# Causal select on GpSimd in the attention, layer 2's gather inside layer 3's blocks, and a new order of layer 0's lookups and of the first loads

### What does this kernel compute?

```python
x = x + L0_attn(ln(x)) + L0_ffn(ln(x))
x = x + L1_attn(ln(x)) + L1_ffn(ln(x))
x = x + L2_attn(ln(x)) + L2_ffn(ln(x))
x = x + L3_attn(ln(x)) + L3_ffn(ln(x))
# x: 1 x 2048 x 512 (the batch and length written inside the parts are not used)
# L0_attn: q * cumsum(k * v) * sigmoid(g)
# L0_ffn:  silu(x @ lut[gate_idx].T) * (x @ lut[up_idx].T), then @ lut[down_idx].T; a table of 16, 1376 hidden
# L1_attn: causal softmax attention, 8 heads of 16, queries and keys rotated
# L2_attn: sequence length 1, so only the value and output projections are left
# L2_ffn:  top 4 of 64 experts for each token, capacity 128, plus two shared experts
#          out.at[tok].add(yb[eid, pos] * weight)
# L3_attn: causal softmax attention, 16 heads of 32, rotated
# L3_ffn:  causal attention, 16 query heads on one key head and one value head chosen per token
```

### What was edited?

In the attention of layers 1 and 3 the mask matmul on the transposed scores goes; GpSimd instead sets the masked exponentials to zero, two heads at a time, before the values are weighed. The mask matmul of the row maximum stays. Layer 1's transfers of finished heads, also issued by GpSimd, are issued for one head in each of four steps. The first keys are loaded in two parts, in a new order, with memsets moved between engines, and eight more row-maximum items run ahead of the first step. Layer 0 looks up 22 pieces in its attention part and 44 in its FFN, ring pieces first. The gather of layer 2 becomes a class that layer 3's blocks call: block 0's tiles before the first block, the tiles of block b+1 during block b.

```diff
-PIECES_DOWN = 2 * J0
-PIECES = PIECES_DOWN + 4 * J0
-PIECES_FIRST = PIECES_DOWN + 4 * (RING - 1)
+RING_FIRST = [("ring", j, n) for j in range(RING - 1) for n in range(4)]
+RING_THEN = [("ring", j, n) for j in range(RING - 1, J0) for n in range(4)]
+DOWN = [("down", j, n) for n in range(2) for j in range(J0)]
+PIECES_FIRST = 22
+ORDER = RING_FIRST + DOWN[:PIECES_FIRST - len(RING_FIRST)] + RING_THEN + DOWN[PIECES_FIRST - len(RING_FIRST):]
+PIECES = len(ORDER)
...
-    SHARE = (2, 2, 1, 2)
+    SHARE = (1, 1, 1, 2)
...
     def piece(j, b):
 
-        n = PIECES_FIRST + NB * j + b
-        return n if n < PIECES else None
+        return PIECES_FIRST + NB * j + b
...
-                pe.wait_ge(look.kept.sem, PIECES_DOWN + 4 * (j + 1))
+                pe.wait_ge(look.kept.sem, ORDER.index(("ring", j, 3)) + 1)
...
+                    pe.wait_ge(look.kept.sem, ORDER.index(("down", J0 - 1, oc // 2)) + 1)
...
-    per_step, done = [], turn_item[0] + 1
+    per_step, done = [], turn_item[0] + 1 + 2 * TPB
...
-        NREADY = 2 if whole else 3
+        NREADY = 1 if whole else 3
...
-                sp.wait_ge(ready.sem, NREADY)
+                if not whole:
+                    sp.wait_ge(ready.sem, NREADY)
+                fetch_keys_halves(0, slice(0, TB), kst_first)
+                fetch_queries(0)
+                fetch_keys(0, slice(0, TB), kf_first)
+                fetch_keys_halves(0, slice(TB, T))
+                fetch(1)
+                fetch_keys(0, slice(TB, T))
                 load(sp, core, finish.pairs)
-                fetch(0)
-                fetch(1)
...
-                        pe.wait_ge(kst_in[keys].sem, kst_loads(u, keys))
+                        if b == 0:
+                            pe.wait_ge(kst_first.sem, 64)
+                        else:
+                            pe.wait_ge(kst_in[keys].sem, kst_loads(u, keys))
...
-                def masks(s):
-
-                    u, qb, j = steps[s]
-                    if j < TPB * qb:
-                        return
-                    if s > 0:
-                        pe.wait_ge(exp_done.sem, 2 * s)
-                    at = span(s).start
-                    for g in range(G):
-                        pe.matmul(k.ps[:, g, at:at + P], k.ident_b[:, :], k.maskT_b[:, :],
-                                  start=True, stop=False, skip_group_check=True)
-
                 def score(s):
...
-                                      qf[at:at + K_S, slot, cols], start=not diagonal, stop=not whole,
+                                      qf[at:at + K_S, slot, cols], start=True, stop=not whole,
...
                     pe.wait_ge(exp_done.sem, 2 * s + 2)
+                    if s in diagonal_steps:
+                        pe.wait_ge(cut.sem, 2 * diagonal_steps.index(s) + 2)
...
-                finish.gpsimd(pool, o_raw, evacuated, NBLOCKS)
+                if not whole:
+                    pool.memset(qst[64:128, :, :, :], 0.0).then_inc(ready.sem, 1)
+                    pool.memset(kst[64:128, :, :, :], 0.0).then_inc(ready.sem, 1)
+                for s in range(NS):
+                    for pair in range(2 if s in diagonal_steps else 0):
+                        e = expT[:, s % 2, 2 * pair:2 * pair + 2, span(s).start:span(s).start + P]
+                        pool.wait_ge(exp_done.sem, 2 * s + pair + 1)
+                        pool.affine_select(out=e, in_=e, compare_op=ALU.is_ge, fill=0.0, base=0,
+                                           pattern=[[0, 2], [1, P]], channel_multiplier=-1).then_inc(cut.sem, 1)
+                    for g in range(G):
+                        if s - 1 - g in last_step:
+                            finish.gpsimd(pool, last_step.index(s - 1 - g), g, o_raw, evacuated)
+                for g in range(G):
+                    finish.gpsimd(pool, NBLOCKS - 1, g, o_raw, evacuated)
+                finish.close(pool, NBLOCKS)
...
-                dve.memset(kf[:, :, :], 1.0).then_inc(ready.sem, 1)
+                LATER = 3 if whole else 3 + G - 1
                 if whole:
                     dve.memset(ones_b[:, :], 1.0).then_inc(ready.sem, 1)
                 else:
-                    dve.memset(kst[64:128, :, :, :], 0.0).then_inc(ready.sem, 1)
-                    dve.memset(qst[64:128, :, :, :], 0.0).then_inc(ready.sem, 1)
+                    dve.memset(kf[:, :, :], 1.0).then_inc(ready.sem, 1)
...
-                        if s - 3 - part in last_step:
-                            finish.vector(dve, last_step.index(s - 3 - part), part, o_raw, evacuated)
+                        if s - LATER - part in last_step:
+                            finish.vector(dve, last_step.index(s - LATER - part), part, o_raw, evacuated)
...
+    def gpsimd(self, pool, b, g, o_raw, evacuated):
+        u, cols = b // NB, slice(b % NB * TB, (b % NB + 1) * TB)
+        at, to = 32 * g, 16 * (HEADS_AT_ONCE * u + g)
+        pool.wait_ge(evacuated.sem, b + 1)
+        pool.dma_start(self.o_c[to:to + 16, 0, cols], o_raw[at:at + 16, b % 2, 0, :])\
+            .then_inc(self.moved[b % 2].sem, 16)
+        pool.dma_start(self.s_c[to:to + 16, cols], o_raw[at + 16:at + 32, b % 2, 0, :])\
+            .then_inc(self.moved[b % 2].sem, 16)
...
-    with nc.Block() as block:
-        def add_back(dve, t):
-            dve.wait_ge(acc_turned.sem, t + 1)
-            xs = k.x[:, :, t * P:(t + 1) * P]
-            dve.tensor_tensor(xs, xs, k.ps[:, t % 2, :].rearrange("p (c n) -> p c n", c=C), ALU.add)\
-               .then_inc(added.sem, 1)
-
...
+    def fetch(self, pool, t):
+        if t >= 2:
+            pool.wait_ge(self.summed.sem, 4 * (t - 1))
+        for c in range(TOPK):
+            pool.indirect_dma_start(
+                out=self.res[:, t % 2, c, :], out_offset=None, in_=self.core.io["slots_y"],
+                in_offset=bass.IndirectOffsetOnAxis(ap=self.slot_out[:, c, t:t + 1], axis=0),
+                bounds_check=SLOTS - 1, oob_is_err=False).then_inc(self.fetched[t % 2].sem, 16)
+    def weigh(self, dve, t):
+        dve.wait_ge(self.fetched[t % 2].sem, 16 * TOPK * (t // 2 + 1))
+        if t >= 2:
+            dve.wait_ge(self.turned.sem, t - 1)
+        a = self.acc[:, t % 2, :]
+        dve.tensor_scalar(a, self.res[:, t % 2, 0, :], self.share[:, 0, t:t + 1], None, ALU.mult)\
+           .then_inc(self.summed.sem, 1)
+        for c in range(1, TOPK):
+            dve.wait_ge(self.summed.sem, 4 * t + c)
+            dve.scalar_tensor_tensor(a, self.res[:, t % 2, c, :], self.share[:, c, t:t + 1], a, ALU.mult, ALU.add)\
+               .then_inc(self.summed.sem, 1)
+    def turn(self, pe, t):
+        k = self.core
+        pe.wait_ge(self.summed.sem, 4 * (t + 1))
+        if t >= 2:
+            pe.wait_ge(self.added.sem, t - 1)
+        for c in range(C):
+            m = pe.transpose(k.ps[:, t % 2, c * P:(c + 1) * P], self.acc[:, t % 2, c * P:(c + 1) * P], k.ident[:, :])
+        m.then_inc(self.turned.sem, 1)
+    def add(self, dve, t):
+        k = self.core
+        dve.wait_ge(self.turned.sem, t + 1)
+        xs = k.x[:, :, t * P:(t + 1) * P]
+        dve.tensor_tensor(xs, xs, k.ps[:, t % 2, :].rearrange("p (c n) -> p c n", c=C), ALU.add)\
+           .then_inc(self.added.sem, 1)
+    def wait_added(self, eng, b):
+        eng.wait_ge(self.added.sem, TPB * (b + 1))
...
+    TURNS = ["k1", "v1", "k3", "f0"]
...
-                    if more and name == "f0":
+                    if more and name in TURNS:
+                        gather.turn(pe, TPB * (b + 1) + TURNS.index(name))
+                    if more and name == "f2":
                         norm.tensor_mean(pe, b + 1)
...
+                    if more and n in (3, 7):
+                        gather.weigh(dve, TPB * (b + 1) + n // 4)
...
+                    if more:
+                        gather.add(dve, TPB * (b + 1) + t)
+                        if t < 2:
+                            gather.weigh(dve, TPB * (b + 1) + 2 + t)
...
+            gather.weigh(dve, 0)
+            for i in range(TPB):
+                if i + 1 < TPB:
+                    gather.weigh(dve, i + 1)
+                gather.add(dve, i)
...
+            for i in range(TPB):
+                gather.fetch(pool, i)
             for b in range(NB):
+                gather.wait_added(pool, b)
                 norm.pool_x(pool, b)
                 norm.pool_squares(pool, b, b % 2)
+                if b + 1 < NB:
+                    for i in range(TPB):
+                        gather.fetch(pool, TPB * (b + 1) + i)
     grp.close()
```

More of the change, by code:

```diff
@@ L118, in __init__ @@
         self.ident_b = sb("ident_b", [P, P], BF16)
-        self.mask_b, self.maskT_b = sb("mask_b", [P, P], BF16), sb("maskT_b", [P, P], BF16)
+        self.mask_b = sb("mask_b", [P, P], BF16)
         self.mean_w = sb("mean_w", [P, P])
@@ L313, in _ @@
             dve.memset(k.eps[:, :], EPS).then_inc(k.stored.sem, 1)
-            dve.wait_ge(k.const.sem, 6)
+            dve.wait_ge(k.const.sem, 4)
```

(156 more changed lines are left out.)

7 lines of the change are left out of this document (2 added, 5 removed).

### What did one profiled run look like?

One profiled execution on the slowest core, in us unless ns is written; L12 is line 12 of the kernel. 1 busy time (PEld: TensorE's weight loads), 2 busy tenths in 40 slices (PEclk: granted clock), 3 DMA queues, 4 the chain that ended last, 5 costly groups with the idle time before them and its releaser, 6 DMA issues. The chain is left out here.

```text
span 4327.0 us, 50049 instructions
## 1 busy us (share of the span) xinstructions
PE 3925.2 (91%) x19748; PEld 1640.2 (38%) x19748; DVE 2066.0 (48%) x3984; ACT 1318.1 (30%) x1887; POOL 299.8 (7%) x336
## 2 busy tenths in 40 slices
PE   7999999799996997999987299978899999999998
PEld 3444444344442323444566144432233333333333
DVE  6765510222116744333122554546666666677661
ACT  5556600111111552111022022212334444444442
POOL 1100000000000111222000600000000000000000
PEclk8999999899997978999999599988999999999999
DMA  6010100200002202100498622232012010000001
GB/s 251 14 55 19 34 10 29 85 15 15 5 10 35 38 8 85 41 20 17 154 340 298 203 69 70 74 104 52 21 50 51 21 33 24 21 19 24 22 4 40
DMA packets 130910, 268.19 MB, mean 62 GB/s; under 512 B 19508, under 2 KB 62132, under 8 KB 128272
## 3 DMA queue, kind: packets, MB, share of 16 engines
q1 hardware_dynamic: 107024, 216.16, 15.6%
q0 software_dynamic: 12288, 28.21, 2.2%
q10 hardware_dynamic: 11392, 20.98, 1.3%
HBM read 181.57 MB, written 89.06 MB: 63 GB/s over the span
## 5 line engine op out<-in xcount | busy, mean ns | idle before, releaser
L1125 DVE TENSOR_REDUCE part_max<-ps 128x1 f32<-128x512 f32 (+2 forms) x1600 | 897.4, 603 | 481.8 <-PE ps L1018 475.1
L1106 ACT ACTIVATE expT<-ps 128x1024 f32<-128x1024 f32 (+3 forms) x800 | 673.0, 893 | 969.9 <-PE ps L1053 821.5
L1018 PE MATMUL ps<-kst,qst 128*128 128x512 bf16 (+4 forms) x1600 | 481.3, 363 | 41.5 <-DVE part_max L1125 39.4
L1047 PE MATMUL ps<-qf,kf 32*128 32x512 f32 (+6 forms) x3200 | 424.0, 600 | 21.4 <-ACT expT L1106 9.8
L283 PE MATMUL ps<-xn,wf 128*128 128x512 f32 x832 | 361.1, 596 | 10.7 <-DVE wf L1465 10.7
L283 PE MATMUL ps<-xn_all,w_ring 128*128 128x512 f32 (+1 forms) x704 | 303.9, 594 | 2.8 <-PEq L493 2.8
L1067 PE MATMUL ps<-expT,ones 128*32 128x512 f32 (+3 forms) x2560 | 293.3, 530 | 0.0
L416 ACT ACTIVATE cand<-bit,table,step 128x256 f32<-128x256 int32 x528 | 265.9, 588 | 30.2 <-DVE bit L432 30.2
L283 PE MATMUL ps<-xn_all,wa 128*128 128x512 f32 x512 | 230.9, 612 | 30.4 <-DVE qg L595 19.0
L1018 PEld LDWEIGHTS ps<-kst,qst 128*128 128x128 bf16 (+1 forms) x1600 | 134.5, 99 | 303.5 <-DVE part_max L1125 233.6
L283 PEld LDWEIGHTS ps<-xn,wf 128*128 128x128 f32 x832 | 158.8, 191 | 209.7 <-issue 198.7
(11 more groups left out here) (259 smaller groups left out, 4277.9 us busy)
## 6 DMA issues: line engine op xcount, KB each, us to landing
w_exp<-in_L_we SPq DMA_DIRECT2D x64, 768.0 KB, 5.3
slots_x<-zero SPq DMA_DIRECT2D x4, 4096.0 KB, 27.0
xe<-slots_x SPq DMA_DIRECT2D x64, 256.0 KB, 7.5
slots_y<-ye ACTq DMA_DIRECT2D x64, 256.0 KB, 6.6
qst<-q_p SPq DMA_DIRECT2D x128, 128.0 KB, 3.0
q_p<-halves SPq DMA_DIRECT2D x36, 256.0 KB, 2.8
idx<-in_L_idx SPq DMA_DIRECT2D x66, 128.0 KB, 2.0
wf<-in_L_wq SPq DMA_DIRECT2D x3, 2816.0 KB, 16.0
```

The lines of the kernel that those rows point to most:

```text
L1018: pe.matmul(k.ps[:, bank, 0:width], qst[0:K_M, b % 2, g, i * P:(i + 1) * P], kst[0:K_M, keys, 0 if quads[u].shared else g, c * TB:c * TB + ...
L1047: m = pe.matmul(k.ps[:, g, cols], kf[at:at + K_S, keys, j * P:(j + 1) * P], qf[at:at + K_S, slot, cols], start=not diagonal, stop=not whol ...
L1106: act.activation(expT[:, s % 2, heads, span(s)], k.ps[:, heads, span(s)], ACT.Exp, scale=scale).then_inc(exp_done.sem, 1)
L1125: dve.tensor_reduce(part_max[:, b % 2, TPB * g + i, c:c + 1], k.ps[:, bank, 0:width], X_AXIS, ALU.max).then_inc(max_emptied.sem, 1)
```

### What were the times without the change?

| What | Value |
|---|---|
| Time, median of 3 runs | 4328.42 us (4325.72 to 4328.96) |
| The profiled execution: time, span | 4328.69 us, 4327.0 us |
| PE (TensorE matmul) busy | 3925.2 us, 91% |
| DVE (VectorE) busy | 2066.0 us, 48% |
| ACT (ScalarE) busy | 1318.1 us, 30% |
| POOL (GpSimd) busy | 299.8 us, 7% |
| Granted TensorE clock, 1900 to 2250 us, 2250 to 2600 us, 2600 to 4250 us | 0.98, 0.81, 0.98 |
| DMA | 268.19 MB, mean 62 GB/s |

### What happened to the run time?

Faster: a run takes 1.7% less time than it did.

The changed kernel takes 4250.49 us (median of 4 runs, 4245.79 to 4257.9) against 4327.07 us before on the same chip: ratio 0.9825, 95% interval 0.9808 to 0.9842. It is 76.6 us faster, half of the 150 us forecast, and above the range of 4130 to 4240 us.

A forecast was written before the change was run, and what follows sets the result against it. TensorE, busy for 91% of the span, was taken to bound the kernel nearly everywhere. Gains of 50, 50, 25 and 15 us sum to 140, with some 10 more from the clock: 4328 less 150 is 4178 us, between 4130 and 4240.

The forecast's parts named there:

- Gather, forecast 50 us: Layer 2's gather, about 101 us of transposes and waiting: a quarter stays exposed, some 30 us; 50 us counted gained.
- Masks, forecast 50 us: Attention of layers 1 and 3: 640 transposed mask matmuls, 64.4 us of TensorE, go; 50 us counted gained after the select.
- allowance of 16 us for the select: 160 diagonal steps: GpSimd's selects, estimated at 0.5 us for two heads, mostly hidden; 0.1 us a step allowed.
- 10 us of gain from a better clock: Whole kernel: fewer holes in TensorE's work keep the granted clock up, some 10 us more gained.
- Lead-ins, forecast 25 us: Starts of both attentions, 52.7 us of waits: a quarter of the keys suffices, layer 3 skips a memset; 25 us gained.
- Layer 0, forecast 15 us: Layer 0's attention part: eight lookups leave VectorE, for which TensorE waited 19.0 us; the FFN has room; 15 us gained.

### Why was the prediction half right?

The direction was right and the size was not: 76.6 us gained of 150 us. The main cause of the gain is the gather's overlap with layer 3's blocks: with the gather put back ahead of them the kernel took 4295.56 us against 4250.49 us, 45.1 us more. With the masks put back on TensorE, and without the select on GpSimd, it took 15.9 us more. The lead-ins, the stretches ahead of the two attentions in which TensorE mostly waits for the first loads, are 15.3 us shorter in the profile after; no run tried them alone. These figures come from different pairs of executions and need not add up exactly.

**Gather, forecast 50 us: right in its mechanism.** The step was to lay 12 of the 16 tiles under layer 3's blocks. TensorE's wait for the gather fell from 83.6 to 39.1 us. The added work of VectorE and GpSimd cost few stalls: the blocks went from 355.0 to 376.2 us, and TensorE was busy for 17.3 of the 21.2 us more, 7.3 us of it with the transposes of the 12 tiles. The granted clock there was 0.97 instead of 1.00; an estimate from that, 352.7 us of busy time at the lower clock, gives the other 10 us. What the forecast left out is that the first tile came 9.4 us later (a wait of 24.0 instead of 14.6 us), most likely since layer 3's weight loads now go out beside the first gathers, where they were issued some 100 us later before; against the kernel before, the stretch from the last expert to the end of the blocks gave 40 us.

**Masks, forecast 50 us, measured 16: the largest miss.** The failing step took the row of the 640 mask matmuls on the transposed scores, 64.4 us busy with a mean of 225 ns, for time that TensorE would get back. 640 times 225 ns is 144 us, so the row itself showed that these matmuls overlap. Four masks in their place, before and then after (start us, length, instruction):

```profile
...
3560.61 0.38 PE L1018 MATMUL ps<-kst,qst 128*128 128x512 bf16 x1
...
3560.83 0.39 PE L1031 MATMUL ps<-maskT_b,ident_b 128*128 128x128 bf16 x4
3561.15 0.71 PE L1047 MATMUL ps<-qf,kf 32*128 32x256 f32 x8
...
```

```profile
...
3498.33 0.38 PE L1024 MATMUL ps<-kst,qst 128*128 128x512 bf16 x1
3498.64 0.71 PE L1043 MATMUL ps<-qf,kf 32*128 32x256 f32 x8
...
```

From the start of the maximum piece to the start of the scores it is 0.54 us with four masks and 0.31 us without: 0.23 us, 57 ns for each mask. In the trace of the kernel before, the masks of layer 3's groups of four start 56 ns apart (median of 127 groups). The mean of 225 ns is the time of one from its start to its modelled end, with the next three already running in it. So 640 masks hold TensorE for 36 us and not for 64, 29 us of it in layer 3. The Trainium skill, page "TensorE: Matmul & The Clock Gate", section "Wait — 56ns, not 53.3ns?", states a distance of 55.6 ns between the starts of back-to-back matmuls of 128 columns at the full clock; this trace agrees with 57 ns. The same page of the Trainium skill, section "Single matmul latency", has (398 + N) / 2.4 ns for one alone; that gives an estimate of 219 ns at 128 columns, and the masks' median here is 219 ns.

Of those 29 us the kernel keeps 16 to 19: with the masks back on TensorE, and without the select, layer 3's attention took 1337.7 us, against 1318.6 to 1322.2 us in three profiles without them, of kernels with the select. Part of the rest goes back to VectorE where the diagonal ends. There TensorE transposes the negated maxima, which VectorE must first have finished; the same place before and after:

```profile
...
3564.19 1.02 DVE L1125 TENSOR_REDUCE part_max<-ps 128x1 f32<-128x512 f32 x2 [0.97 <-PE ps L1018]
...
3564.80 0.24 PE L1053 MATMUL ps<-m_row,ones_b 3*128 3x128 bf16 x4
3564.96 0.28 PE L1005 MATMUL ps<-ident,neg_max 128*16 128x128 f32 x1
...
```

```profile
...
3501.76 1.02 DVE L1134 TENSOR_REDUCE part_max<-ps 128x1 f32<-128x512 f32 x2 [1.05 <-PE ps L1024]
...
3502.15 0.24 PE L1049 MATMUL ps<-m_row,ones_b 3*128 3x128 bf16 x4
...
3502.51 0.28 PE L1008 MATMUL ps<-ident,neg_max 128*16 128x128 f32 x1
...
```

Before, the transpose starts 0.16 us after the start of the last score matmuls, and after the change 0.36 us after it. In both it starts 0.75 to 0.77 us after VectorE's reduction of the pieces does, so that reduction sets it in both, and without the masks TensorE only waits longer. The interval from the first exponentials of a diagonal's last step to those of the next step, by their starts in the timeline, shows what this costs. At layer 3's 24 places where no mask stood in that next step, its mean is 4.11 us with the masks back and 4.32 us after the change: 5 us given back. With neither mask nor select it is 4.32 us too, so the select does not cause it. Another 4 to 6 us are lost one step earlier, where the mean interval over 32 places fell by 0.05 to 0.10 us in the profiles with the select and not by the 0.23 us of four masks; what holds it there is open. The allowance of 16 us for the select was too large: with neither mask nor select in layer 3 the kernel took 4248.7 us, the same within the spread of the runs, and layer 3's attention 2 to 5 us less than with the select.

**Layer 1's attention, not foreseen.** Its steady part, without its lead-in, became longer, not shorter: 273.9 us before at a granted clock of 0.87 (of the full 2.4 GHz), 283.2 us after at 0.81. With the masks put back and the select taken out it took 274.7 us at 0.87; in all four profiles without the masks it took 277 to 283 us at 0.81 to 0.83. So the masks' 7 us there (128 of 57 ns) were not gained, and a few more were lost, with a lower clock. No run parts the missing masks from the added select in layer 1; TensorE's waits for the select were 2.0 us in the whole kernel. The forecast had reckoned 10 us of gain from a better clock. The mean over the whole span was 0.947 before and 0.948 after in the profiled executions, and 0.945 to 0.947 and 0.948 to 0.952 over all; in the long stretches that TensorE fills, the clock stayed (0.98 in layer 0's FFN, 0.99 in layer 3's attention) or fell (1.00 to 0.97 in layer 3's blocks), so the term has no support there.

**Lead-ins, forecast 25 us, measured 15.3** (29.7 to 24.0 us in layer 1, 57.5 to 47.9 us in layer 3). The forecast let TensorE start on a quarter of the keys and knew that layer 1 still waits for memsets, now on GpSimd, but put no time on them. The loads do need less time; the memsets need more. Before, and then after (timeline, start us and length):

```profile
...
1306.19 3.47 DVE L1148 MEMSET kf<- 128x4096 f32 x1 [1.21 <-PEq L1345]
1311.43 6.88 DVE L1152 MEMSET kst<- 64x8192 uint32 x1 [1.76 <-issue]
1318.69 1.76 DVE L1153 MEMSET qst<- 64x2048 uint32 x1 [0.38 <-issue]
...
1321.35 1.83 SPq L927 DMA_DIRECT2D kst<-k_p  x4
...
```

```profile
...
1304.40 3.51 POOL L1110 MEMSET qst<- 64x4096 bf16 x1 [160.50 <-POOLq L1356]
1305.31 3.47 DVE L1161 MEMSET kf<- 128x4096 f32 x1 [1.20 <-PEq L1356]
1307.84 13.75 POOL L1111 MEMSET kst<- 64x16384 bf16 x1
1321.62 1.75 SPq L925 DMA_DIRECT2D kst<-k_p  x4
...
```

GpSimd needs 3.51 + 13.75 us for what VectorE did in 6.88 + 1.76 us, so the first key load is issued at 1321.62 us instead of 1321.35, although the stage began earlier. For each element the two engines are alike, 0.84 to 0.86 ns: GpSimd wrote the zeroes as bf16, VectorE as half as many words of 32 bits. The gain lies in the loads themselves: 5.6 us from that issue to TensorE's first matmul, where it was 12.3 us.

**Layer 0, forecast 15 us, measured 0.2.** Eight of the 30 lookups left the attention part, and the 19 us that TensorE waits there for VectorE were put down to lookups in general. The waits stand at the block ends, behind the two lookups that VectorE does ahead of the last column's products. The change took lookups from the first two columns and left those two, so the wait stayed at 19.1 us. With the same number of lookups and none at the last column it fell to 2.5 us, and the kernel took 4231.55 us, 18.9 us less than the changed kernel.

### What carries over to other kernels?

What short matmuls in a row cost is read from start to start in the timeline, not from their busy sum or mean length: here 57 ns against 100 (64.4 us over 640) and 225. Before work is taken from an engine, look up which instruction stands directly ahead of the wait; two lookups in each block removed elsewhere gave nothing, and two in each block moved from the right place gave 19 us. The gather, in which TensorE mostly waited, gave the largest gain here, 45 us, when most of it was laid under blocks that TensorE fills.

### What did the runs show of the hardware?

The select of GpSimd on 128x256 f32 took 0.41 us, and 320 of them in the same stages as VectorE's reductions left those as they were: mean 603 ns over all 1600 row maxima, before and after.

The same zeroes took GpSimd twice VectorE's time: 13.75 us against 6.88 us for 64 partitions of 16384 bf16, which VectorE wrote as 8192 words of 32 bits. That is 0.84 ns an element on either engine, so the factor goes with the width of the elements; GpSimd with words of 32 bits was not tried.

In layer 1's last steps, of 17-row scores and 32-column weighing, the granted clock was 0.50, the lower of its two levels (1.2 GHz), while TensorE was busy for 95% of 40 us, in the kernel before as after. The row before:

```profile
...
1590.00:1630.00 40.00, 38.06 (x164) 7.65 (x160) 0.00 (x0) 17.77 (x19) 0.00 (x0) 0.50 0.00 1
...
```
